# Sorted-pairs expert kernel: three weight loads ahead of the gathers, token rows summed on TensorE, block products on GpSimd

### Which function is being tuned?

```python
# RMS norm, gate, softmax, top 2 of E = 8 experts
xn = rms_w * (x * rsqrt(mean(x * x, -1) + 1e-6))
gate_w = softmax(xn @ wg_W + wg_b + (cond @ gg_W + gg_b))
topk_w, topk_i = top_k(gate_w, 2)
cw = sum(one_hot(topk_i, E) * topk_w[..., None], axis=-2)
# every expert: H = 128 -> M = 256 -> M = 256 -> H = 128
h1 = relu(einsum('bsh,ehm->bsem', x, W1) + b1)
h2 = relu(einsum('bsem,emn->bsen', h1, W2) + b2)
out_e = einsum('bsen,enh->bseh', h2, W3) + b3
x = x + einsum('bseh,bse->bsh', out_e, cw)
# a spectral gate and two quaternion products: linear in x, one 128x128 matrix
x = x + ifft(fft(x_quat, axis=1) * spectral_gate).real, rotated by q_left and conj(q_right)
```

### What does the change do?

- `gate_w` is loaded from GpSimd's queue, behind the first memset, and no longer from ScalarE's queue.
- The third weight load no longer waits; the fourth waits for the gather of tile 0.
- TensorE sums the token rows: two matmuls for each of 16 blocks (row part, block part) into the same 24 columns. VectorE copies that into `token_row` in one operation. The part that tells the two halves of the pairs apart is a third set of 16 matmuls behind it, and `pair_row` is made later, for the stores alone.
- The products of `in_tile_01` with the block numbers move from VectorE to GpSimd, two of them.
- `cw` is made behind `ends`; six filling matmuls are left of ten; tile 1 is turned behind layer 2 of tile 0.

```diff
--- before.py
+++ after.py
@@ -60,12 +60,11 @@
 PAIRS = K * T * P
 TILES = (PAIRS + E * (P - 1)) // P
 TPAD = 24
-IDS = 32
-EMPTY = IDS * P
+EMPTY = 2 * PAIRS
 LATE = 9
 AHEAD = 8
 WEIGHTS = 12
-KEEP_WARM = 10
+KEEP_WARM = 6
 SCATTERED = TILES - LATE
 
 
@@ -109,7 +108,8 @@
         row = sb("row", [P, 1])
         above = sb("above", [P, P], BF16)
         steps = sb("steps", [P, E])
-        block_id = sb("block_id", [P, K * T])
+        block_at = sb("block_at", [P, K * T])
+        pair_at = sb("pair_at", [P, K * T])
         minus_half = sb("minus_half", [P, T])
         zeros8 = sb("zeros8", [P, E])
 
@@ -139,7 +139,7 @@
         in_row = sb("in_row", [P, K * T, P], BF16)
         in_tile = sb("in_tile", [P, K * T, 2, TPAD], BF16)
         in_tile_01 = sb("in_tile_01", [P, K * T, TPAD])
-        pair_hi = sb("pair_hi", [P, TPAD])
+        in_tile_pair = sb("in_tile_pair", [P, K * T, TPAD], BF16)
         pair_row = sb("pair_row", [P, TPAD], U32)
         token_row = sb("token_row", [P, TPAD], U32)
         past = sb("past", [P, E])
@@ -196,7 +196,8 @@
         gate_ps = bank_1[0][:, 0:T * E].rearrange("p (t e) -> p t e", e=E)
         gbias_ps = bank_1[0][:, T * E:T * E + B * E]
         rank_ps = bank_1[1][:, 0:(T + 1) * E]
-        pair_ps = bank_2[0][:, 0:2 * TPAD]
+        token_ps = bank_2[0][:, 0:TPAD]
+        pair_ps = bank_2[0][:, TPAD:2 * TPAD]
         cwT_ps = bank_2[1][0:T * E, 0:P]
         place_ps = bank_2[1][:, 2 * P:2 * P + 3 * TPAD]
 
@@ -243,6 +244,7 @@
         rows_done = sem("rows_done")
         pair_done = sem("pair_done")
         rows_ready = sem("rows_ready")
+        pair_row_ready = sem("pair_row_ready")
         ends_done = sem("ends_done")
         expert_done = sem("expert_done")
         exp_done = sem("exp_done")
@@ -253,6 +255,9 @@
         tile_01_done = sem("tile_01_done")
         tile_v1_done = sem("tile_v1_done")
         tile_v2_done = sem("tile_v2_done")
+        tile_pair_done = sem("tile_pair_done")
+        pair_at_done = sem("pair_at_done")
+        pair_part_done = sem("pair_part_done")
         cw_value_done = sem("cw_value_done")
         place_done = sem("place_done")
         cw_place_done = sem("cw_place_done")
@@ -301,9 +306,9 @@
             for j in range(TILES):
                 if j >= WEIGHTS:
                     sp.wait_ge(l3_done, j - WEIGHTS + 1)
-                elif j == 2:
-
-                    sp.wait_ge(x_rows_in[1], 16)
+                elif j == 3:
+
+                    sp.wait_ge(x_rows_in[0], 16)
                 e = sp.value_load(expert_i[j:j + 1, 0:1], min_val=0, max_val=E - 1)
                 sp.dma_start(w[j % WEIGHTS][:, :], weights[bass.ds(e, 1), :, :]).then_inc(w_in[j % WEIGHTS], 16)
                 sp.dma_start(bias[j % WEIGHTS][:, :], biases[bass.ds(e, 1), :, :]).then_inc(w_in[j % WEIGHTS], 16)
@@ -328,6 +333,7 @@
 
             tt = nc.gpsimd.tensor_tensor
             nc.gpsimd.memset(zero[:, :], 0.0).then_inc(zero_ready, 1)
+            pool.dma_start(gate_w[:, :], small[:, 0:1 + E]).then_inc(gate_w_in, 16)
             nc.gpsimd.memset(minus_half[:, :], -0.5).then_inc(const_step, 1)
             nc.gpsimd.iota(row_u[:, :], [[0, 1]], base=0, channel_multiplier=1).then_inc(const_step, 1)
             pool.wait_ge(const_step, 2)
@@ -340,7 +346,8 @@
             nc.gpsimd.iota(row[:, :], [[0, 1]], base=0, channel_multiplier=1, allow_small_or_imprecise_dtypes=True).then_inc(const_step, 1)
             nc.gpsimd.iota(column[:, :], [[1, T * P]], base=0, channel_multiplier=0, allow_small_or_imprecise_dtypes=True).then_inc(const_step, 1)
             nc.gpsimd.iota(steps[:, :], [[P, E]], base=0, channel_multiplier=0, allow_small_or_imprecise_dtypes=True).then_inc(const_step, 1)
-            nc.gpsimd.iota(block_id[:, :], [[-1, K * T]], base=IDS, channel_multiplier=0, allow_small_or_imprecise_dtypes=True).then_inc(const_step, 1)
+            nc.gpsimd.iota(block_at[:, :], [[0, K], [P, T]], base=0, channel_multiplier=0, allow_small_or_imprecise_dtypes=True).then_inc(const_step, 1)
+            nc.gpsimd.iota(pair_at[:, :], [[T * P, K], [0, T]], base=-EMPTY, channel_multiplier=0, allow_small_or_imprecise_dtypes=True).then_inc(pair_at_done, 1)
             nc.gpsimd.memset(chosen[:, T, :], 0.0).then_inc(chosen_zeroed, 1)
             pool.wait_ge(const_step, 8)
             nc.gpsimd.tensor_scalar(above[:, :], column[:, 0:P], row[:, 0:1], None, ALU.is_gt).then_inc(above_done, 1)
@@ -381,6 +388,14 @@
             then(tt(expert_f[:, :], past[:, 0:1], past[:, 1:2], ALU.add))
             nc.gpsimd.tensor_scalar(expert_i[:, :], expert_f[:, :], float(E - 1), None, ALU.min).then_inc(expert_done, 1)
 
+
+            pool.wait_ge(tile_01_done, 1)
+            tt(in_tile[:, :, 1, :], in_tile_01[:, :, :], block_at[:, :].unsqueeze(2).to_broadcast([P, K * T, TPAD]),
+               ALU.mult).then_inc(tile_v2_done, 1)
+            pool.wait_ge(pair_at_done, 1)
+            tt(in_tile_pair[:, :, :], in_tile_01[:, :, :], pair_at[:, :].unsqueeze(2).to_broadcast([P, K * T, TPAD]),
+               ALU.mult).then_inc(tile_pair_done, 1)
+
             def gather(j):
                 nc.gpsimd.indirect_dma_start(x_rows[j][:, :], None, tokens,
                                              bass.IndirectOffsetOnAxis(ap=token_row[:, j:j + 1], axis=0)).then_inc(x_rows_in[j], 16)
@@ -391,10 +406,11 @@
                                              bounds_check=PAIRS - 1, oob_is_err=False).then_inc(y_out, 16)
 
             pool.wait_ge(warm_in, 16)
-            pool.wait_ge(rows_ready, 2)
+            pool.wait_ge(rows_ready, 1)
             for j in range(AHEAD):
                 gather(j)
             pool.wait_ge(y_zero_out, 16)
+            pool.wait_ge(pair_row_ready, 1)
 
             for j in range(SCATTERED):
                 store(j)
@@ -404,7 +420,6 @@
         @block.scalar
         def _(act):
             fn = nc.scalar.activation
-            act.dma_start(gate_w[:, :], small[:, 0:1 + E]).then_inc(gate_w_in, 16)
             act.dma_start(x_tok[:, TB:T, :], x_blocks[:, TB:T, :]).then_inc(x_tok_in[1], 16)
             act.dma_start(xT[:, 1, :], x_t[:, 1, :]).then_inc(x_in[1], 16)
             act.wait_ge(const_step, 8)
@@ -521,14 +536,14 @@
             nc.vector.reciprocal(scale[:, :], total[:, :]).then_inc(norm_step, 1)
             dve.wait_ge(norm_step, 2)
             tt(prob[:, :, :], prob[:, :, :], bc(scale[:, :]), ALU.mult).then_inc(norm_step, 1)
-            dve.wait_ge(norm_step, 3)
-            tt(cw[:, :, :], prob[:, :, :], chosen[:, 0:T, :], ALU.mult).then_inc(cw_done, 1)
             dve.wait_ge(const_step, 8)
             dve.wait_ge(rank_done, 1)
             then(tt(full[:, :, :], rank_ps[:, T * E:].unsqueeze(2).to_broadcast([P, E, E]),
                     steps[:, :].unsqueeze(1).to_broadcast([P, E, E]), ALU.is_gt))
             then(reduce(count[:, :], full[:, :, :], AX.X, ALU.add))
             nc.vector.tensor_tensor_scan(ends[:, :], count[:, :], zeros8[:, :], 0.0, ALU.add, ALU.add).then_inc(ends_done, 1)
+            dve.wait_ge(norm_step, 3)
+            tt(cw[:, :, :], prob[:, :, :], chosen[:, 0:T, :], ALU.mult).then_inc(cw_done, 1)
             dve.wait_ge(ends_done, 1)
             then(tt(base[:, :], ends[:, :], count[:, :], ALU.subtract))
             then(stt(place[:, :, :], base[:, :].unsqueeze(1).to_broadcast([P, T, E]), float(P),
@@ -545,17 +560,11 @@
             dve.wait_ge(column_b_done, 1)
             dve.wait_ge(route, steps_[0])
             for n in range(K * T):
-                if n == 4:
-                    dve.wait_ge(tile_01_done, 1)
-                    tt(in_tile[:, :, 1, :], in_tile_01[:, :, :], block_id[:, :].unsqueeze(2).to_broadcast([P, K * T, TPAD]),
-                       ALU.mult).then_inc(tile_v2_done, 1)
                 ts(in_row[:, n, :], column_b[:, :], slot_row[:, n:n + 1], None, ALU.is_equal).then_inc(rows_done, 1)
             then(tt(picked[:, :, :, :], mask[:, :, :, :], prob[:, :, :].unsqueeze(1).to_broadcast([P, K, T, E]), ALU.mult))
             then(reduce(cw_pair[:, :, :].rearrange("p k t -> p (k t)"), picked[:, :, :, :].rearrange("p k t e -> p (k t) e"), AX.X, ALU.add))
             dve.wait_ge(pair_done, 1)
-            then(ts(pair_hi[:, :], pair_ps[:, TPAD:], -float(P), float(EMPTY), ALU.mult, ALU.add))
-            then(tt(pair_row[:, :], pair_hi[:, :], pair_ps[:, 0:TPAD], ALU.add))
-            ts(token_row[:, :], pair_row[:, :], T * P - 1, None, ALU.bitwise_and).then_inc(rows_ready, 2)
+            nc.vector.tensor_copy(token_row[:, :], token_ps).then_inc(rows_ready, 1)
 
 
             flat_cw = cw_pair[:, :, :].rearrange("p k t -> p (k t)")
@@ -564,9 +573,14 @@
             then(nc.vector.tensor_copy(cw_part[1][:, :], cw_left[0][:, :]))
             then(tt(cw_left[1][:, :], cw_left[0][:, :], cw_part[1][:, :], ALU.subtract))
             then(nc.vector.tensor_copy(cw_part[2][:, :], cw_left[1][:, :]))
+
+            dve.wait_ge(rows_ready, 1)
+            dve.wait_ge(tile_01_done, 1)
```

(12 more changed lines are left out.)

### What does the profiler show before the change?

The page is one execution under the profiler, slowest core; times in us unless marked ns, Lnnn a source line. Parts: engine busy times, 40 slices in busy tenths (PEclk is TensorE's granted clock), DMA queues, the critical chain, the costliest instruction groups (busy, mean ns, idle before and its releaser), DMA issues.

```text
span 111.5 us, 1942 instructions
## 1 busy us (share of the span) xinstructions
PE 86.0 (77%) x557; PEld 71.5 (64%) x558; DVE 51.8 (47%) x159; ACT 30.4 (27%) x88; POOL 49.2 (44%) x79
## 2 busy tenths in 40 slices
PE   6779469977259755941369549999999999999980
PEld 2182255346159636931169339999999999998960
DVE  5948899801134205320135125487755553345141
ACT  1310020013023202301013213354564444432150
POOL 5997850477707763777527735545420000000000
PEclk9995875599985996799557995999999999999999
DMA  2955005724957988798848899798508400000006
GB/s 55 337 201 235 0 0 175 206 56 94 326 121 251 294 297 239 223 338 301 244 133 268 208 282 191 254 264 253 183 15 253 123 0 3 6 0 0 0 0 188
DMA packets 13026, 18.44 MB, mean 165 GB/s; under 512 B 4803, under 2 KB 9092, under 8 KB 12888
## 3 DMA queue, kind: packets, MB, share of 16 engines
q1 hardware_dynamic: 10440, 15.14, 42.8%
q0 software_dynamic: 1216, 2.40, 9.6%
q10 hardware_dynamic: 1360, 0.79, 2.4%
HBM read 15.92 MB, written 2.49 MB: 165 GB/s over the span
## 4 chain that ended last, share of the span: by engine, by line
PE 53%; another core or an unknown queue 19%; DVE 10%; DMA 7%; issue 6%; ACT 1%; SPq 0%; DVEq 0%; POOLq 0%
PE bank L697 19%; PE bank_y L707 10%; PE bank L687 9%; DMA xT<-x_t 4%; PE acc L716 4%; PE acc L719 4%; DMA x_rows<-x,token_row 3%; DVE in_row L552 2%; PE bank_x L679 2%; PE bank L752 2%; PE bank L632 2%; PE acc L725 2%; DVE h L579 1%; ACT h L433 1%
## 5 line engine op out<-in xcount | busy, mean ns | idle before, releaser
L697 PE MATMUL bank<-h,w 128*128 128x128 f32 x184 | 28.7, 302 | 7.8 <-issue 4.8
L697 PEld LDWEIGHTS bank<-h,w 128*128 128x128 f32 x184 | 26.2, 214 | 9.9 <-issue 6.0
L579 DVE TENSOR_SCALAR h<-bank,bias 128x128 f32<-128x128 f32 x46 | 15.8, 350 | 33.9 <-remote 16.8
L433 ACT ACTIVATE h<-bank,bias 128x128 f32<-128x128 f32 x46 | 16.8, 367 | 44.8 <-PE bank L697 21.8
L385 POOL DMA_INDIRECT x_rows<-x,token_row x23 | 22.3, 970 | 11.5 <-issue 6.4
L707 PE MATMUL bank_y<-w,h 128*128 128x128 f32 x92 | 17.6, 311 | 8.8 <-issue 6.1
L390 POOL DMA_INDIRECT y_dram<-y,pair_row x14 | 14.0, 1003 | 17.9 <-DVE y L584 13.1
L707 PEld LDWEIGHTS bank_y<-w,h 128*128 128x128 f32 x92 | 14.2, 212 | 10.7 <-issue 7.1
L687 PE MATMUL bank<-x_cols,w 128*128 128x128 f32 x92 | 16.0, 302 | 0.6 <-issue 0.6
L687 PEld LDWEIGHTS bank<-x_cols,w 128*128 128x128 f32 x92 | 13.8, 215 | 1.1 <-issue 1.0
L425 ACT ACTIVATE x_cols<-bank_x 128x128 f32<-128x128 f32 x23 | 6.4, 277 | 14.3 <-PE bank_x L679 8.9
(11 more groups left out here) (126 smaller groups left out, 73.8 us busy)
## 6 DMA issues: line engine op xcount, KB each, us to landing
w<-weights SPq DMA_DIRECT2D x23, 512.0 KB
y_dram<-y_all SPq DMA_DIRECT2D x1, 1024.0 KB, 4.0
y_all<-y_dram SPq DMA_DIRECT2D x4, 256.0 KB, 3.6
bias<-biases SPq DMA_DIRECT2D x23, 2.0 KB
x_rows<-x,token_row POOLq DMA_INDIRECT x23, 3.8
x_tok<-x SPq DMA_DIRECT2D x1, 256.0 KB, 3.1
x_tok<-x ACTq DMA_DIRECT2D x1, 256.0 KB, 4.2
xT<-x_t SPq DMA_DIRECT2D x1, 256.0 KB, 4.8
```

What stands on the lines that cost most here:

```text
L433: fn(h[j % 2][:, 0, :], ps[0][:, 0:P], ACT.Relu, bias=bias[j % WEIGHTS][:, MC * layer:MC * layer + 1]).then_inc(mine, 1)
L579: ts(h[j % 2][:, 1, :], ps[1][:, 0:P], bias[j % WEIGHTS][:, MC * layer + 1:MC * layer + 2], 0.0, ALU.add, ALU.max).then_inc(mine, 1)
L697: last = mm(bank_2[m][:, 0:P], w[j % WEIGHTS][:, at:at + P], h1[j % 2][:, c, :], start=c == 0, stop=c == MC - 1)
```

### What were the times without the change?

| | |
|---|---|
| median of 3 runs | 113.38 us (113.25 to 113.83) |
| profiled execution | 113.25 us, span 111.5 us |
| busy share of the span | PE 77%, PEld 64%, DVE 47%, ACT 27%, POOL 44% |
| DMA moved | 18.44 MB, mean 165 GB/s |
| chain of waits | PE 53%, another core or an unknown queue 19%, DVE 10%, DMA 7%, issue 6% |
| gate products end | 8.30 us |
| last pair of `in_row` operations, then `cw_pair` ends | 18.49 us, 19.02 us |
| first gather lands; tile 0 turned from | 23.44 us; 23.48 us |
| first product of tile 0 | 24.45 us |
| 24 to 68 us | TensorE busy 27.0 of 44 us |
| 68 to 105 us | TensorE busy 37.0 of 37 us |

### Did it help?

Run time went up by 2.7%.

The changed kernel is slower: 119.19 us median of 12 runs against 113.97 us median of 12 runs of the kernel before, and a ratio of 1.0272, 95% interval [1.0204, 1.0339]. That is about 3.1 us. The times of one kernel scatter here from run to run (115.98 to 121.36 us after, 113.25 to 119.06 us before), so a profile is one execution out of that spread. A ratio takes only the runs of each kernel within 1.5% of its fastest one, and the profiled run of the changed kernel, 119.97 us (span 118.2 us), is not among them, while that of the kernel before, 113.25 us (span 111.5 us), is.

What follows compares the result with a forecast made beforehand. The prediction took the weight stream to pace 24 to 68 us and TensorE to be full from 68 us. Terms -2.3 + 0.5 + 1.0 = -0.8 gave 112.6 us, range 110.3 to 115.2.

Steps and rivals of the forecast that it cites:

- The gate's load: At the start, GpSimd issues one more transfer; its issue time was to land on the routing, +0.5 us.
- The lead of the weight stream: From 24 to 68 us, two weight loads brought forward were to save 2.0 to 2.5 us; -2.3 us taken.
- VectorE's waits that no engine of the core ends: Five VectorE waits between 24 and 68 us, 16.8 us over 17 loads owed, claimed to shrink about 1.0 us per load.
- The token table: Before tile 0, 32 stationary loads at half clock, about 0.1 us each, were to end `token_row` at 20.5 us, +0.7 us.
- The first turn's delay: At tile 0's turn, half-clock table matmuls and filling were to push it up to +2 us; +1.0 taken with the table.
- The strongest way to the other side: Half-clock table, tile 0 2 us later, GpSimd's transfer 0.7 us, early load only moving waits: 115.0 us; slower had 0.35.

### Why was the prediction wrong?

The forecast was 112.6 us, faster, in a range up to 115.2 us. The kernel came out 2.7% slower. The main cause of the outcome is that the tiles start later: in the profiled executions the first layer 3 begins at 34.90 us instead of 27.55, and from there to the last one it takes 74.6 us instead of 75.5. The largest piece that an experiment shows by itself is the load of `gate_w` from GpSimd's queue: moved alone in the kernel before, it makes that kernel 1.69% slower (interval 0.35 to 3.03%), 1.9 us. The second piece is the first gather, held up by the early third weight load: 2.15 us in the profiles. A third of the same size, 2.66 us between layer 1 and layer 3 of tile 0, goes with the new place of tile 1's turn (which made 1.3 us of it when done alone), and its price in time is not shown. The prices don't simply add: with only the load of `gate_w` put back the ratio stayed at 1.031, with only the third weight load put back it was 1.019, with both 1.010 (interval 0.995 to 1.026), against 1.027 for the whole change.

- **The gate's load was mis-sized, 0.5 us taken, 2.4 us in the trace.** The prediction charged GpSimd's time of issue alone, which came to 0.73 us. What counted is when the data came: issued at 1.31 us it was used at 6.78 us, 5.4 us to landing against 2.0 us from ScalarE's queue. VectorE stands in front of it for 3.8 us, so the squares, `rinv` and the gate products all move; the logits start at 10.77 instead of 8.33 us. The DMA view of the kernel before had the 2.0 us, and the first DMA that GpSimd issued there took 5.7 us; those two rows would have priced it. What makes the landing this late no run shows: VectorE's memset of `y_all` (1.23 to 2.99 us) ran beside the issue in both kernels and was not moved. The Trainium skill ("DMA: Bandwidth & Descriptors", section "Latency and other measured facts") gives about 1 us to the first byte for a DMA that GpSimd issues and about 0.6 us for SyncE's and ScalarE's. The direction agrees with this trace, but the difference to landing measured here, 3.4 us, is far more than the 0.4 us between those first bytes.
- **The lead of the weight stream didn't come, -2.3 us taken.** The prediction had the fourth load near 24 us, with a gather that lands as fast as before. But 512 KB more stood ahead of the gathers. In all four kernels with the third load early TensorE waited 1.0 to 2.9 us for the first gather, and the turn came 4.7 to 6.3 us after the gather's issue (5.0 us in the changed kernel, 4.7 us with the early load alone). In the seven with the load behind the gathers that wait was at most 0.7 us, and the turn came after 2.7 to 3.3 us in six of them (2.9 us in the kernel before, 3.3 us with the load put back); in the seventh, with ten filling matmuls behind the new table, it was 4.9 us, and TensorE was busy until then. The fourth load waits for that same gather: it went out at 29.02 us, against 29.21 before. One load was brought forward, from 26.32 to 22.55 us, at the price of 2.15 us at the gather. The Trainium skill says ("DMA: Bandwidth & Descriptors", section "Issuing engines are not separate DMA queues") that transfers of all issuing engines run on the same 16 DMA engines and interleave. The delayed gathers agree with shared engines, but sharing isn't shown to be all of it: with `gate_w` put back and the load early, the DMA engines were busy at a share of only 0.27 from 25 to 26 us, and the first gather still came into use at 27.14 us.
- **What a lead is worth stays unshown.** The prediction let VectorE's waits that no engine of the core ends (16.8 us in the kernel before) shrink with the loads still owed. With the third load early and nothing else changed the fourth load did go out 2.6 us earlier, and the time from first to last layer 3 fell from 75.5 to 73.3 us. But it also was 72.0 us with the third load put back in the changed kernel and 73.6 us with nothing but six filling matmuls, where there was no lead, and those waits came to 12.1 us in that last kernel. So a difference of 2 us on this way isn't a lead's, and the early load alone gave no gain: its ratio was 1.0125 (interval 0.998 to 1.027).
- **The token table: the half clock came, the cost didn't.** The prediction took +0.7 us for 32 stationary loads at half clock, 0.1 us each, read from seven loads in a window of 0.60 us, in which they were busy for 0.46 us and `in_row` set the pace. The clock was 0.50 in the changed kernel too, where ten loads were busy for 0.35 us, so the loads kept up, and from the logits to `token_row` it took 11.51 us instead of 11.28, +0.2 us. The limit was VectorE: sixteen `in_row` operations took 3.89 us, since two of them stood still for 0.87 us each beside the products on GpSimd; the kernel before needed 3.14 us for its sixteen and the product between them, and the prediction saw 0.5 us less.
- **The first turn's delay had another reason than the one named.** Up to +2 us were foreseen from filling matmuls and table products at half clock. In the changed kernel TensorE had finished them and waited 1.58 us for the gather. The named reason stood close behind: with the third load put back TensorE went from these products to the turn without a wait. The clock itself was not the price: with ten filling matmuls in the changed kernel it was at 1.00 and the kernel no faster (ratio 1.061); with six of them alone in the kernel before the ratio was 1.004 (interval 0.995 to 1.013).
- **The turn of tile 1 behind layer 2 was not priced at all.** In five of six traces of kernels with the whole change or most of it, ScalarE's copy of the turned tile 1 began 1.0 to 3.3 us after the turn (0.5 us in the sixth), against 0.3 to 0.5 us in four traces of the old order. From layer 1 to layer 3 of tile 0 it took 5.6 to 6.9 us in these six, and 3.1 to 4.3 us in the four. The new place alone moved the copy from 0.3 to 1.4 us behind the turn and that distance from 3.1 to 4.4 us; the median was 117.03 against 115.41 us, without an interval. That it costs time is likely and not shown.
- **The strongest way to the other side had the direction and not the causes.** It had tile 0 starting 2 us later through the half clock, `gate_w` costing 0.7 us and the early load removing nothing, and gave 115.0 us; its terms add up to 116.1 us (113.4 + 2.0 + 0.7). Tile 0's layer 1 started 4.7 us later, through the landing of `gate_w` and of the first gather. That 116.1 us comes near the 2.7% measured (116.5 us) is luck.

What stays open: how much of the 2.7% each part bears, since a kernel with `gate_w`, the third load and the filling all put back still had a ratio of 1.035 (interval 1.019 to 1.051), against 1.010 (0.995 to 1.026) for the one that kept six filling matmuls. A part of that is in its profile: with ten of them TensorE reached the first turn 4.9 us after the gather's issue without having waited for it, with six after 3.3 us.

### What carries over to other kernels?

Price a DMA that changes its queue by the landing time of a transfer on the new queue, not by the issue time, and look at what stands behind it in each engine's order: here 4.5 KB moved to GpSimd's queue cost 2.4 us of routing. Before a bulk load is put ahead of a small transfer that the critical path waits for, ask what the small one will share: an idle stretch of DMA was filled, and the gather of tile 0 came into use 1.7 to 3.0 us later for it. And check whether the next load in line waits for the very transfer that is slowed; then the lead is one load and no stream.

### What did the runs show of the hardware that was not expected?

- VectorE stood still beside the 16 blocks' products that moved to GpSimd. In the kernel before twelve `in_row` operations took 2.03 us, 0.17 us apart. In the changed one two of them took 0.87 us or nearly, and each ended near a product on GpSimd (19.26 and 20.05 us):

```profile
18.41 0.85 POOL L393 TENSOR_TENSOR in_tile<-in_tile,block_at 128x384 bf16<-128x384 f32 x1
18.48 1.62 DVE L563 TENSOR_SCALAR in_row<-column_b,slot_row 128x128 bf16<-128x128 bf16 x2
...
19.22 0.83 POOL L396 TENSOR_TENSOR in_tile_pair<-in_tile,pair_at 128x384 bf16<-128x384 f32 x1
...
19.23 0.87 DVE L563 TENSOR_SCALAR in_row<-column_b,slot_row 128x128 bf16<-128x128 bf16 x1
```

  The others stood 0.16 us apart. So the 0.55 us taken off VectorE came back as about 1.3 us of standing. It is so in every profile: the longest `in_row` operation took 0.87 us in all six kernels with the products on GpSimd, and 0.25 us in the five with the one product on VectorE. The Trainium skill ("SBUF — State Buffer", section "Who interferes with whom") says that VectorE and GpSimd contend for one shared pair of ports, that it is an exclusive lock, and that VectorE's `tensor_scalar` can take part. These rows agree; no run here put the product back by itself.
- Engines stand still together around a weight load that goes out amid the gathers, while GpSimd works on. With the load of `gate_w` and the third weight load both put back in the changed kernel, SyncE, VectorE and ScalarE resume within 0.1 us of each other:

```profile
28.54 0.01 SPq L313 DMA_DIRECT2D w<-weights  x1
...
28.89 0.27 PE L699 MATMUL bank_x<-sm,x_rows 128*128 128x128 f32 x1
...
31.43 0.00 SPq L313 DMA_DIRECT2D w<-weights  x1
31.49 0.35 DVE L593 TENSOR_SCALAR h<-bank,bias 128x128 f32<-128x128 f32 x1 [3.43 <-remote]
31.52 0.28 ACT L440 ACTIVATE x_cols<-bank_x 128x128 f32<-128x128 f32 x1 [3.74 <-issue]
```

  The turn was done at 29.2 us and its copy began at 31.52. What makes them stand is not shown by any run here.
- The sixteen instructions of the gate products took 1.92 us in some executions and 3.55 us in others, both with a granted clock of 1.00 from 6 to 8 us and a start near 6 us. It moved the logits from about 8.3 to between 9.7 and 10.2 us in three of the profiled kernels, a part of the scatter.
